# Each head projected on its own into the scores' buffer, and weighted by one over its denominators afterwards

**Trace summary.** One profiled execution on the slowest core, in us unless ns is written; L12 is line 12 of the kernel. 1 busy time (PEld: TensorE's weight loads), 2 busy tenths in 40 slices (PEclk: granted clock), 3 DMA queues, 4 the chain that ended last, 5 costly groups with the idle time before them and its releaser, 6 DMA issues.

```text
span 1394.5 us, 26898 instructions
## 1 busy us (share of the span) xinstructions
PE 1366.4 (98%) x10707; PEld 772.5 (55%) x10707; DVE 896.8 (64%) x1877; ACT 703.2 (50%) x1077; POOL 1162.2 (83%) x530
## 2 busy tenths in 40 slices
PE   6899999999999999999999999999999999999998
PEld 2545555555555555555555656555555555555554
DVE  8676665666566666666666666667666666656646
ACT  2454445554455445544456544564556544555453
POOL 0499999998988888888877877778788999999994
PEclk9899999999999999999999999999999999999999
DMA  6000100001000032000002012102120000100001
GB/s 175 0 4 14 44 31 5 9 1 35 24 3 7 1 114 37 3 7 27 32 5 45 22 51 91 39 19 51 36 71 3 7 5 7 62 5 5 7 1 31
DMA packets 50734, 39.62 MB, mean 28 GB/s; under 512 B 12112, under 2 KB 46928, under 8 KB 50608
## 3 DMA queue, kind: packets, MB, share of 16 engines
q1 hardware_dynamic: 49584, 35.80, 9.0%
q0 software_dynamic: 1024, 2.10, 0.5%
HBM read 31.84 MB, written 6.05 MB: 27 GB/s over the span
## 4 chain that ended last, share of the span: by engine, by line
PE 93%; DVE 4%; ACT 2%; issue 1%; DMA 0%; SPq 0%; DVEq 0%; ACTq 0%
PE sc L729 32%; PE ob L735 31%; PE mb L712 12%; PE pb L696 4%; PE pb L745 2%; PE pb L763 2%; PE pb L754 2%; PE pb L705 2%; DVE mx L1246 2%; PE pb L720 1%; PE pb L850 1%; PE pb L860 1%; DVE p_sum L1307 1%; ACT probs L1060 1%; DVE k_lo L1236 0%
## 5 line engine op out<-in xcount | busy, mean ns | idle before, releaser
L638 POOL TENSOR_TENSOR p_sum<-p_sum,probs 128x1024 f32<-128x1024 f32 x434 | 1033.1, 2380 | 131.2 <-ACT probs L1060 57.5
L1246 DVE TENSOR_REDUCE mx<-mb 128x2 f32<-128x1024 f32 x331 | 404.5, 1222 | 208.6 <-PE mb L712 208.2
L735 PE MATMUL ob<-probs,v_sb 128*64 128x512 f32 x2048 | 487.5, 597 | 0.0
L1062 ACT ACTIVATE probs<-sc 128x1024 f32<-128x1024 f32 x256 | 248.6, 1023 | 331.1 <-PE sc L729 183.1
L1059 ACT ACTIVATE probs<-sc,e_near 128x512 f32<-128x512 f32 x256 | 176.4, 689 | 295.2 <-PE sc L729 176.3
L1251 DVE CUSTOM_DVE_ANT_0 mb<-mb,max_tables_sb 128x512 f32<-128x512 f32 x346 | 232.7, 710 | 112.4 <-issue 112.2
L735 PEld LDWEIGHTS ob<-probs,v_sb 128*64 128x64 f32 x2048 | 134.6, 137 | 198.9 <-issue 190.2
L712 PE MATMUL mb<-k_hi,q_hi 64*128 64x512 f32 x1008 | 229.6, 450 | 8.3 <-DVE mx L1246 4.8
L712 PEld LDWEIGHTS mb<-k_hi,q_hi 64*128 64x128 f32 x1008 | 94.7, 184 | 213.9 <-issue 118.4
L729 PE MATMUL sc<-q_hi,k_hi 64*128 64x512 f32 x1024 | 203.6, 394 | 0.0
L729 PE MATMUL sc<-q_lo,k_hi 64*128 64x512 f32 x1024 | 202.8, 392 | 0.0
(11 more groups left out here) (121 smaller groups left out, 804.0 us busy)
## 6 DMA issues: line engine op xcount, KB each, us to landing
max_tables_sb<-bias_by_distance SPq DMA_DIRECT2D x16, 576.0 KB, 4.1
w_sb<-in_L_ffn_w SPq DMA_DIRECT2D x58, 128.0 KB, 2.2
e_near<-bias_by_distance SPq DMA_DIRECT2D x16, 384.0 KB, 4.4
sorted_tokens<-zeros SPq DMA_DIRECT2D x1, 1856.0 KB, 11.2
b_t<-in_L_ffn_b SPq DMA_DIRECT2D x29, 64.0 KB, 3.0
sorted_outputs<-xs SPq DMA_DIRECT2D x7, 256.0 KB, 3.8
y<-in_L_attn_hidden_states SPq DMA_DIRECT2D x4, 256.0 KB, 3.4
out<-y SPq DMA_DIRECT2D x4, 256.0 KB, 2.2
```

The source lines that it names most:

```text
L638: pool.tensor_tensor(s[:, :, :], s[:, :, :], ring(r)[:, :, :], ALU.add).then_inc(p_summed, 1)
L735: mm = pe.matmul(ob[rows(h), :], v_sb[vpar][:, u, rows(h)], ring(T * c + u)[:, h, :], start=(u == 0), stop=(u == T - 1), tile_position=(0, ...
L1062: act.activation(p[:, :, :], s[:, :, :], ACT.Exp).then_inc(exp_done, 1)
L1246: dve.tensor_reduce(mx[c % 2][:, :, at, b], bank[:, :, :], AX.X, ALU.max).then_inc(mb_done, 1)
```

**Old kernel.**

| what | value |
|---|---|
| median of 3 runs | 1396.35 us (1396.03 to 1396.81) |
| the profiled execution's own time | 1396.36 us |
| its span in the profile | 1394.5 us |
| TensorE matmuls busy | 1366.4 us (98%) |
| VectorE busy | 896.8 us (64%) |
| ScalarE busy | 703.2 us (50%) |
| GpSimd busy | 1162.2 us (83%) |
| chain that ended last, by engine | PE 93%, DVE 4%, ACT 2%, issue 1% |
| in that chain: spreading (L754), projection (L763) | 2%, 2% |
| busy time of the groups of spreading, projection | 35.0 us, 35.9 us |

**Computes.**

```python
q = heads(hidden_states @ Wq); k = heads(hidden_states @ Wk); v = heads(hidden_states @ Wv)
scores = jnp.einsum('bhqd,bhkd->bhqk', q, k) + bias
attn = jax.nn.softmax(scores.astype(jnp.float32), axis=-1)
out = jnp.einsum('bhqk,bhkd->bhqd', attn, v)
out = out.transpose(0, 2, 1, 3).reshape(B, S, H * Dh)
return out @ Wo
...
x = x + attention(xn) + experts(xn)
```

**Patch.** The output of a chunk is stored as it comes, not divided by its denominators. TensorE projects each head on its own: the 64 rows of a head in the stored output and the 64 rows of the weights, in that head's half of the array's rows, 128 tokens at a time, into `sc[0]`, the buffer that holds the scores of even units. This takes place in block 6 behind the maxima, once the exponential of that block's first unit has read the buffer. VectorE then does eight operations of 128x128: head's projection times its reciprocals (one per token and head, a scalar for each partition) plus `y`, back to `y`; the second head's four wait for the first head's. The scores of block 7 wait for these (`proj_done`). The tasks of spreading and of projecting in `pb`, `o_norm` and its multiplication are gone; at the end of the kernel the last projection comes ahead of the last denominators.

```diff
@@ -166,8 +166,6 @@
             out[c, 3, 0] = (PREFIX, 0)
         else:
             out[c, 3, 0] = (DEN, c - 1)
-            out[c, 4, 0] = (SPREAD, c - 1)
-            out[c, 6, 0] = (PROJ, c - 1)
         if not (last and c + 1 >= CH):
             out[c, 7, 0] = (MROW, c + 1)
         before, g = group_in(i, c - 1), group_in(i, c)
@@ -532,7 +536,7 @@
                 behind_hidden(i, 0)
                 if not first and not last:
 
-                    sp.wait_ge(pb_done, pb_at(i, (PROJ, -1)))
+                    sp.wait_ge(proj_ready, CH * i)
                 if not last:
                     load_wo(i + 1)
                 behind_outputs(i, 1)
@@ -747,22 +748,14 @@
                                                tile_position=(0, half * HALF))
                 return mm
 
-            def spread():
-
+            def project_out(n, w):
+
+                pe.wait_ge(o_stored, n + 1)
                 for t in range(TC):
                     for h in range(2):
-                        mm = pe.matmul(pb[rows(h), t * P:(t + 1) * P],
-                                       rden[:, h * TC + t:h * TC + t + 1].to_broadcast([P, HALF]), ident[:, :],
-                                       start=True, stop=True, tile_position=(0, h * HALF))
-                return mm
-
-            def project_out(w):
-                for t in range(TC):
-                    for half in range(2):
-                        at = t * P + half * HALF
-                        mm = pe.matmul(pb[rows(half), t * P:(t + 1) * P], o_norm[:, at:at + HALF], w,
-                                       start=True, stop=True, tile_position=(0, half * HALF))
-                return mm
+                        mm = pe.matmul(sc[0][:, h, t * P:(t + 1) * P], o_raw[rows(h), t * P:(t + 1) * P], w[rows(h), :],
+                                       start=True, stop=True, tile_position=(h * HALF, 0))
+                mm.then_inc(proj_ready, 1)
 
             def choices(bank, m):
 
@@ -884,15 +877,9 @@
 
                     pe.wait_ge(p_summed, RING + UNITS * i + T * c)
                     mm = denominators([p_sum[m % 2]])
-                elif kind == SPREAD:
-                    mm = spread()
                 elif kind == PREFIX:
                     pe.wait_ge(seen_done, 4)
                     mm = counts()
-                elif kind == PROJ:
-                    if m == 0:
-                        pe.wait_ge(wo_in[par], 8 * (i + (1 if par else 2)))
-                    mm = project_out(wo_sb[:, 1 - par if m < 0 else par, :])
                 elif kind == MROW:
                     pe.wait_ge(mcol_done, CH * i + m + 1)
                     mm = maxima_row()
@@ -929,6 +916,9 @@
                         for k in range(BLOCK):
                             u = BLOCK * b + k
                             n = UNITS * i + T * c + u
+                            if k == 0 and b == PROJ_BLOCK + 1 and not (first and c == 0):
+
+                                pe.wait_ge(proj_done, CH * i + c)
                             if u == 0 and not (first and c == 0):
 
                                 if c:
@@ -943,6 +933,11 @@
                                 max_task(c, b, 1)
                         max_task(c, b, max(1, len(maxes[c, b]) - 1))
 
+                        if b == PROJ_BLOCK and not (first and c == 0):
+                            if c == 1:
+                                pe.wait_ge(wo_in[par], 8 * (i + (1 if par else 2)))
+                            pe.wait_ge(exp_done, UNITS * i + T * c + BLOCK * b + 1)
+                            project_out(CH * i + c - 1, wo_sb[:, par if c else 1 - par, :])
                         pb_task(i, par, first, last, c, b, 0)
                         if b == 0 and first and c == 0:
                             continue
@@ -963,14 +958,11 @@
             pe.wait_ge(exp_done, UNITS * PAIRS)
             for k in range(BLOCK):
                 values(1, CH - 1, T - BLOCK + k)
+            project_out(CH * PAIRS - 1, wo_sb[:, 1, :])
             pe.wait_ge(pb_done, pb_before(PAIRS))
             pe.wait_ge(p_summed, RING + UNITS * PAIRS - T // 2)
             pe.wait_ge(odd_summed, T // 2)
             denominators(p_sum).then_inc(pb_ready, 1)
-            pe.wait_ge(pb_done, pb_before(PAIRS) + 1)
-            spread().then_inc(pb_ready, 1)
-            pe.wait_ge(pb_done, pb_before(PAIRS) + 2)
-            project_out(wo_sb[:, 1, :]).then_inc(pb_ready, 1)
 
         @block.scalar
         def _(act):
@@ -1306,15 +1298,20 @@
                 dve.wait_ge(odd_summed, u // 2)
                 dve.tensor_tensor(s[:, :, :], s[:, :, :], ring(T * c + u)[:, :, :], ALU.add).then_inc(odd_summed, 1)
 
-            def normalise(stored):
-
-                dve.wait_ge(o_stored, stored)
-                return dve.tensor_tensor(o_norm[:, :], pb[:, :], o_raw[:, :], ALU.mult)
-
-            def add_projected(c):
-
-                rows_of_chunk = y[:, TC * c:TC * (c + 1), :].rearrange("p t d -> p (t d)")
-                dve.tensor_tensor(rows_of_chunk, pb[:, :], rows_of_chunk, ALU.add).then_inc(pb_done, 1)
+            def add_projected(n, den):
+
+                dve.wait_ge(proj_ready, n + 1)
+                dve.wait_ge(pb_done, den)
+                for h in range(2):
+                    for t in range(TC):
+                        to = y[:, TC * (n % CH) + t, :]
+                        a = dve.scalar_tensor_tensor(out=to, in0=sc[0][:, h, t * P:(t + 1) * P],
+                                                     scalar=rden[:, h * TC + t:h * TC + t + 1], in1=to,
+                                                     op0=ALU.mult, op1=ALU.add)
+                    if h == 0:
+                        a.then_inc(proj_half, 1)
+                        dve.wait_ge(proj_half, n + 1)
+                a.then_inc(proj_done, 1)
 
             def pair(i, par, first, last):
                 maxes, pbt = max_tasks(first, last), PB_TASKS[i]
@@ -1340,6 +1337,8 @@
                             if k == 0 and len(maxes[c, b]) > 2:
                                 max_task(c, b, 1)
                         max_task(c, b, max(1, len(maxes[c, b]) - 1))
+                        if b == PROJ_BLOCK and not (first and c == 0):
+                            add_projected(CH * i + c - 1, pb_at(i, (DEN, c - 1)))
                         for k in range(2):
                             if (c, b, k) not in pbt:
                                 continue
@@ -1352,12 +1351,6 @@
                             elif kind == DEN:
                                 dve.wait_ge(pb_ready, ready)
                                 dve.reciprocal(rden[:, :], pb[:, 0:2 * TC]).then_inc(pb_done, 1)
-                            elif kind == SPREAD:
-                                dve.wait_ge(pb_ready, ready)
-                                normalise(CH * i + c).then_inc(pb_done, 1)
-                            elif kind == PROJ:
-                                dve.wait_ge(pb_ready, ready)
-                                add_projected(m % CH)
                             elif kind == PREFIX:
                                 dve.wait_ge(pb_ready, ready)
                                 expert_tiles()
@@ -1388,7 +1381,7 @@
                             part = slice(TC * q, TC * (q + 1))
                             dve.wait_ge(weighted, q + 1)
                             if q == CH - 2:
-                                dve.wait_ge(pb_done, pb_at(i, (PROJ, q)))
+                                dve.wait_ge(proj_done, CH * i + q + 1)
                             dve.tensor_tensor(y[:, part, :], xn[:, part, :], y[:, part, :], ALU.add).then_inc(y_done, 1)
                         if first and (c, b) == (0, 0):
                             choose()
@@ -1400,11 +1393,8 @@
             pairs(pair)
             dve.wait_ge(pb_ready, pb_before(PAIRS) + 1)
             dve.reciprocal(rden[:, :], pb[:, 0:2 * TC]).then_inc(pb_done, 1)
-            dve.wait_ge(pb_ready, pb_before(PAIRS) + 2)
-            normalise(CH * PAIRS).then_inc(pb_done, 1)
-            dve.wait_ge(pb_ready, pb_before(PAIRS) + 3)
             dve.wait_ge(y_done, CH)
-            add_projected(CH - 1)
+            add_projected(CH * PAIRS - 1, pb_before(PAIRS) + 1)
 
 
 
```

More of the change, by code:

```diff
@@ L55 @@
 CW = TILES + MT
-KEY, QRY, VAL, DEN, SPREAD, PROJ, MROW, SORTED, HID, OUT, LOGITS, PREFIX = range(12)
+KEY, QRY, VAL, DEN, MROW, SORTED, HID, OUT, LOGITS, PREFIX = range(10)
 def near_window(c, kt):
@@ L216, in sums_for @@
     return (T * chunk + u // 2 + 1, 0) if u % 2 == 0 else (0, u // 2 + 1)
+PROJ_BLOCK = 6
 GELU_BLOCK = (4, 7, 6, 5)
@@ L306, in build @@
         o_raw = sb("o_raw", [P, QB])
-        o_norm = sb("o_norm", [P, QB])
         wo_sb = sb("wo_sb", [P, 2, D])
@@ L378, in build @@
         o_stored = sem("o_stored")
+        proj_ready = sem("proj_ready")
+        proj_half = sem("proj_half")
+        proj_done = sem("proj_done")
         mb_ready = sem("mb_ready")
@@ L563, in _ @@
                 sp.wait_ge(y_done, c + 1)
```

(1 more changed line is left out.)

**Predicted.** TensorE, busy 98% of the span, was taken to bound the kernel; 1396.35 us less 29 removed plus 35 added (31 of waits, 3 to 4 for wider weights) gave about 1402 us, range 1386 to 1414.

**Outcome.** The edit cost 1.4% of the run time.

The changed kernel takes 1416.87 us (median of 4 runs, 1415.21 to 1418.30) against 1396.58 us for the kernel before in the same comparison: a ratio of 1.0143, 95% interval 1.0128 to 1.0158, so it is slower by 20.3 us. The profiled execution took 1415.21 us, with a span of 1413.4 us against 1394.5 us: the traces explain 18.9 us, and the rest is how far that execution lies under the median.

A forecast was written before the change was run, and what follows sets the result against it.

The forecast's parts named there:

- the spreading: Spreading of the denominators, removed from TensorE's stream: about 0.87 us per chunk, thirty-one times, 27 us saved.
- the two waits: TensorE waits in every pair: the projection for the exponential of block 6's first unit, block 7's scores for the weighted additions.
- The tail: End of the kernel after the last projection: some 2.5 us shorter with spreading and multiplication gone.
- The waits of an ordinary pair: Both TensorE waits over chunks 0 to 3: 1.6 + 0.75 + 0.8 + 0.8, about 3.95 us per pair.
- the wait for the additions: Block 7's scores wait for eight additions 0.23 us apart: 0.8 us in chunks 2 and 3, about 0.25 in 0 and 1.
- a way to about 1415 us: Slower case: the eight weighted additions do not overlap and take the full 292 ns each; no chance of its own given.
- the wider weights: Weight loads of the projection in its new form on TensorE: 3 to 4 us added over the kernel.
- over eight pairs: Step multiplying the waits of one pair, about 3.95 us, by eight pairs: 31 us added.

**Why the prediction was wrong.**

The change takes the spreading of the denominators out of TensorE's stream and puts the projection into the scores' buffer. The kernel runs over 8 pairs of heads, each with 4 chunks of queries, each chunk with 8 blocks; the spreading stood in block 4 and the projection stands in block 6. Forecast were 1402 us, slower, with a range to 1414; measured were 1416.87 us. The direction and the two waits were right, the sum of what was added was too small: the terms of the forecast add up to 5 us more than before (rounded there to 6), the two profiled executions differ by 18.9 us.

**The main cause of the measured outcome** is TensorE's waiting for the buffer `sc[0]`: before the projection, until ScalarE has read it, and after it, until VectorE has added. With the eight weighted additions replaced by one plain addition, and with the exponential hastened in chunks 0 and 1 (the bias that VectorE puts into the scores first was left out for that unit), the kernel took 1380.65 us instead of 1416.87; with the whole change moved one block earlier, where TensorE has another task between projection and scores, 1395.10 us. In the trace of the changed kernel the stretch from the first scores of block 6 to those of block 7 is 44.3 us longer over the kernel, of which 8.4 us are the projection's own new form, and block 4, without the spreading, is 26.4 us shorter.

**What is taken away** was right: 27 us were forecast for the spreading, 26.4 us came. The tail was forecast 2.5 us shorter and is 1.9 us shorter; the eight additions there take 2.29 us instead of 1.95.

**The waits of an ordinary pair** were right in sum: 3.95 us forecast, 4.0 us measured. In block 6 they are 1.48, 0.87, 0.64 and 0.64 us in chunks 0 to 3 (the added time of the block, less 0.27 us for the projection's form), 3.63 us. The other 0.1 us per chunk lies in block 7, 2.9 us over the kernel: the weights of the scores that wait are loaded only when the wait is over, where before they were loaded 0.23 us ahead, so the second matmuls of these scores come 0.1 us later. With the one plain addition, where TensorE does not wait, the 2.9 us were gone. Two errors met in the wait for the additions. A weighted addition takes 344 ns and they follow 0.28 us apart on average, where 0.23 was estimated; but TensorE arrives later than assumed, as its projection is longer. The Trainium skill (VectorE: DVE Perf Modes, in the section on the TRN2 errata) says that a latency is paid between instructions, so that many small tiles pay it each; by its formula for fp32 additions, (N + 151) / 0.96, 512 elements take 691 ns and 128 take, as an estimate, 291 ns. The traces agree for plain additions (691 and 292 ns), and show 344 ns for this operation, with a scalar of its own for each partition.

The forecast also named a way to about 1415 us, additions that follow at the full 292 ns each. That number was nearly met, by luck: the additions do follow at 0.28 us, but the ordinary pairs did not get dearer by it, and the missing time lies elsewhere.

**The projection's new form** was undersized: 3 to 4 us were forecast for the wider weights. Where nothing waits, it adds 0.27 us per chunk, 8.4 us over 31 chunks: 0.17 us in its own slot, 0.05 us each in the values behind it and in the way from the block's first scores to it. A weight load of 64 columns takes 137 ns, one of 128 takes 188 ns. The Trainium skill (TensorE: Matmul & The Clock Gate, section LDWEIGHTS) gives the time as columns over 1.2 in ns, whatever the rows; by this, an estimate, 64 columns more are 53 ns, and the loads here differ by 51. The loads themselves are longer than the 53 and 107 ns that it gives.

**The step that failed** is "over eight pairs": the waits of one ordinary pair were taken eight times. Five chunks do not behave so, and cost 8 us more. (Pairs are counted from 0; the experts are computed in pairs 4 and 5.)

- Chunk 0 of pair 4: 5.36 us added in block 6, where pairs 1 to 3 have 1.75. TensorE idled 1.16 and 1.33 us there, and its granted clock fell to half, which cost 2.6 us (last section).
- Chunk 0 of pair 5: 2.72 us. Block 4 is 0.87 us shorter here too, but in block 6 the wait of TensorE for the maxima, 0.34 us before, is now 1.20 us: ScalarE is behind with the experts' activation (its copy of the next keys starts 0.70 us after the block's first scores, before 0.16 us ahead of them), and VectorE behind it. What the spreading's removal gave is given back.
- Chunk 3 of pairs 4 and 5: 1.72 and 1.09 us instead of 0.91. Just before, in block 5, ScalarE has the activation of the experts, so the exponential comes late.
- The last chunk: 3.43 us instead of 0.91. VectorE takes part in summing the exponentials there and adds the experts' outputs, and the additions for the scores stand behind that work.

Term by term the forecast fell 13.9 us short: 8.3 us in these chunks and the rest of the last pair, 4.9 us in the projection's form, and 0.7 us in the other terms together.

The last chunk in the timeline of the changed kernel:

```profile
1392.46 1.16 PE L756 MATMUL sc<-wo_sb,o_raw 64*128 64x128 f32 x16 [0.19 <-ACT probs L1054]
...
1393.26 2.85 DVE L1385 TENSOR_TENSOR y<-xs,y 128x512 f32<-128x512 f32 x1
...
1396.03 2.28 DVE L1308 SCALAR_TENSOR_TENSOR y<-sc,rden,y 128x128 f32<-128x128 f32 x8
...
1398.36 0.50 PE L730 MATMUL sc<-q_hi,k_hi 64*128 64x512 f32 x2 [2.88 <-DVE y L1308]
```

The projection is finished at 1393.62, but VectorE comes to it only at 1396.03, and TensorE waits 2.88 us. Right in front of the additions stands that of the experts' outputs (L1385), which took 2.85 us here (2.84 in the kernel before) and 0.68 us one block earlier; why is open.

The sum as measured: -26.4 for the spreading, +27.6 for the waits of ordinary chunks in block 6 (3.63 us times 8, less the first chunk, which has no projection), +2.9 for them in block 7, +8.4 for the projection's form, +8.3 for the exceptions (8.1 in those listed, 0.2 in the last pair's chunks 0 and 2), under 0.1 elsewhere, -1.9 at the tail: 18.9 us, as the spans differ.

**What to carry to other kernels.**

A task put into a buffer that is part of a running pipeline costs two waits, until the buffer is read and until it is free again; price both against what the waiting engine has to do meanwhile, and place the task where that is most: one block earlier was worth 21.8 us here. Two waits on one path hide each other: with the eight additions cut to one the kernel gained 20.7 us, with the exponential ahead of the projection hastened 9.8 us, with both 36.2, which is 5.7 us more than the two gains added up. And a wait that is priced in an ordinary stage is not to be multiplied by the number of stages before the odd ones (first, last, those with extra work on another engine) have been looked at.

**What the runs showed of the hardware.**

Two short waits of TensorE close together came with a fall to half its clock. Stretches of the changed kernel in chunk 0 of pair 4; each row has the stretch, its length, the busy times of PE, PEld, DVE, ACT and POOL, the granted clock, the share of DMA and GB/s.

```profile
738.00:745.00 7.00, 7.00 (x44) 3.45 (x42) 2.91 (x4) 6.94 (x13) 5.65 (x3) 1.00 0.26 57
745.00:752.00 7.00, 4.51 (x32) 3.01 (x30) 5.01 (x9) 3.00 (x6) 5.53 (x4) 0.77 0.00 1
752.00:760.00 8.00, 8.00 (x40) 3.43 (x36) 5.36 (x11) 2.20 (x3) 3.29 (x2) 0.78 0.03 8
```

The granted clock is a mean over each stretch, between full speed, 2.4 GHz, and half, 1.2 GHz; the fall began in the second and ended in the third. What TensorE did before and during it, from the timeline:

```profile
747.49 0.49 PE L713 MATMUL mb<-k_hi,q_hi 64*128 64x512 f32 x2 [1.16 <-DVE mx L1238]
...
749.32 2.08 PE L756 MATMUL sc<-wo_sb,o_raw 64*128 64x128 f32 x16 [1.33 <-ACT probs L1052]
...
751.33 3.68 PE L736 MATMUL ob<-probs,v_sb 128*64 128x512 f32 x8
```

The clock was already at half before the second wait was over (0.50 from 748.80 to 749.30). The values take 3.68 us where they take 1.94 otherwise. Pair 5 has the same two waits (1.20 and 1.32 us) at full clock, and its block is 2.6 us shorter, which is what the fall cost. In the kernel before the granted clock is 1.00 from 738 to 752 us.

The experiments bear on the cause. With the exponential hastened and the additions left as they are, the wait for the maxima is still there in chunk 0 of pair 4, and behind it only a shorter one for the additions:

```profile
745.01 0.50 PE L713 MATMUL mb<-k_hi,q_hi 64*128 64x512 f32 x2 [1.21 <-DVE mx L1238]
...
749.34 0.51 PE L730 MATMUL sc<-q_hi,k_hi 64*128 64x512 f32 x2 [0.64 <-DVE y L1308]
```

There the granted clock is 1.00 from 745 to 752 us, and 1.00 in chunk 0 of pair 5 too; it stayed full as well when the plain addition was put in besides. With the plain addition alone the waits are 1.21 and 1.32 us in pair 4 and 1.19 and 1.32 us in pair 5, and the clock fell in both (0.76 from 738 to 745 us, 0.78 from 922 to 929). With the change one block earlier TensorE idles once, for 1.96 us, and the clock fell in both pairs again (0.76 from 731 to 738 us, 0.78 from 915 to 922). So in chunk 0 of pairs 4 and 5 the fall came in five of the six cases in which TensorE had the wait for the exponential (1.32 to 1.96 us), and in none of the four in which it was taken away. This speaks strongly for the waits as the cause, but one execution of each kernel was traced, and that pair 5 of the changed kernel kept its clock after the same waits stays unexplained. In chunk 0 of pairs 1 to 3 and 6 the changed kernel waits 1.2 us for the exponential and for nothing else just before, and its clock stayed full.
